# A graph layer on one core: other lags for the z steps that run between the tiles of the second pass

## The diff under test

The z steps named below take longer lags, in tiles: `times_w1` 2 instead of 1, `turn_z` 4 instead of 3, `turn_sq` 8 instead of 5, `low_z` and `split_sq` 7 instead of 6, `copy_sqt` 10 instead of 8. `add_second`, `make_z`, `square_z` and `copy_z` keep theirs. Round q = 14 (C - 2) keeps every lag that it had, and round 15 isn't placed by this function.

```diff
-        def z_at(m, lag):
+        def z_at(m, lag, late):
 
-            return [q for q in range(C - 1) if z_from[q] + lag == m]
+            return [q for q in range(C - 1) if z_from[q] + (late if q == C - 2 else lag) == m]
...
-                for q in z_at(m, 5):
+                for q in z_at(m, 5, 5):
                     square_z(q)
-                for q in z_at(m, 6):
+                for q in z_at(m, 6, 6):
                     copy_z(q)
-                for q in z_at(m, 8):
+                for q in z_at(m, 10, 8):
                     copy_sqt(q)
...
-                for q in z_at(m, 2):
+                for q in z_at(m, 2, 2):
                     add_second(q)
-                for q in z_at(m, 4):
+                for q in z_at(m, 4, 4):
                     make_z(q)
-                for q in z_at(m, 6):
+                for q in z_at(m, 7, 6):
                     low_z(q)
                     split_sq(q)
...
-                for q in z_at(m, 1):
+                for q in z_at(m, 2, 1):
                     times_w1(q)
-                for q in z_at(m, 3):
+                for q in z_at(m, 4, 3):
                     turn_z(q)
-                for q in z_at(m, 5):
+                for q in z_at(m, 8, 5):
                     turn_sq(q)
```

## What the kernel has to compute

```python
h = relu(layernorm(x))
d = 1 / sqrt(sum(A, axis=-1))
z = d[:, None] * (A @ (d[:, None] * h)) @ W1 + b1
z = leaky_relu(z, 0.1)
sq = sum(z * z, axis=-1)
d2 = maximum(sq[:, None] + sq[None, :] - 2 * (z @ z.T), 0)
S = exp(-sqrt(d2 + 1e-10) / 2)         # the 4 largest of each row are kept
A2 = S + A
d' = 1 / sqrt(sum(A2, axis=-1))
out = x + d'[:, None] * (A2 @ (d'[:, None] * h)) @ W2 + b2
```

## Where the time went without the edit

| | us |
|---|---|
| median of 3 runs | 2867.9 |
| the runs | 2858.12, 2867.9, 2868.42 |
| profiled execution, its own time | 2860.76 |
| its span in the trace | 2858.9 |
| busy: TensorE (PE) | 2594.7 (91%) |
| busy: VectorE (DVE) | 2510.4 (88%) |
| busy: ScalarE (ACT) | 1539.5 (54%) |
| busy: GpSimd (POOL) | 936.5 (33%) |

### Profiler output for the unedited kernel

How to read it: one execution, slowest core, us unless ns; L and a number is a source line. 1 busy time by engine, 2 the same in 40 slices (tenths; PEclk the granted TensorE clock), 3 DMA queues, 4 the chain that set the end, 5 groups by cost and what they waited for, 6 DMA issues and landing times. The chain is left out here.

```text
span 2858.9 us, 30044 instructions
## 1 busy us (share of the span) xinstructions
PE 2594.7 (91%) x10592; PEld 1800.5 (63%) x10592; DVE 2510.4 (88%) x1516; ACT 1539.5 (54%) x2292; POOL 936.5 (33%) x759
## 2 busy tenths in 40 slices
PE   1467899999999988898999999999999989999998
PEld 1234444444677766566777676777777757778887
DVE  7899999876788887999999999999999997788886
ACT  1211200001777766445666666666666647778886
POOL 0000000000000001002455555555555507888873
PEclk9678899999999999988999999999999999999999
DMA  9999999988798883001333333333233359999997
GB/s 402 421 421 419 422 418 418 382 338 296 280 340 329 325 302 137 14 0 57 105 123 109 115 114 117 107 107 128 100 125 102 118 174 378 374 367 395 399 393 271
DMA packets 152198, 710.66 MB, mean 249 GB/s; under 512 B 20688, under 2 KB 21072, under 8 KB 83440
## 3 DMA queue, kind: packets, MB, share of 16 engines
q1 hardware_dynamic: 137088, 671.15, 61.4%
q0 software_dynamic: 13264, 33.20, 3.4%
q10 hardware_dynamic: 1696, 4.39, 0.4%
HBM read 696.01 MB, written 12.60 MB: 248 GB/s over the span
## 5 line engine op out<-in xcount | busy, mean ns | idle before, releaser
L583 ACT ACTIVATE v<-zz 128x1024 f32<-128x1024 f32 x512 | 524.4, 1027 | 440.0 <-PE zz L1240 396.2
L766 POOL TENSOR_TENSOR itL<-ringS,itH 128x512 fp32r<-128x512 f32 x384 | 494.0, 1294 | 344.1 <-ACT itH L601 342.5
L1003 DVE MAX8 top<-v 128x8 f32<-128x8192 f32 x64 | 555.8, 8684 | 7.5 <-ACT v L583 7.4
L1009 DVE FIND_INDEX8 idx<-top,v 128x8 uint32<-128x8192 f32 x64 | 555.9, 8685 | 0.0
L1062 DVE TENSOR_TENSOR tL<-ringT,tH 128x1024 fp32r<-128x1024 f32 x300 | 370.8, 1275 | 95.2 <-ACT tH L659 90.8
L1238 PE MATMUL zz<-zTH 128*128 128x512 f32 x1024 | 436.2, 426 | 0.0
L1240 PE MATMUL zz<-zTH,zTL 128*128 128x512 f32 x1024 | 407.7, 398 | 0.0
L1239 PE MATMUL zz<-zTL,zTH 128*128 128x512 f32 x1024 | 405.5, 396 | 0.0
L829 POOL DMA_INDIRECT nbr<-hs_dram,I x256 | 343.6, 1342 | 92.2 <-issue 81.7
L927 DVE TENSOR_TENSOR sL<-v,sH 128x1024 fp32r<-128x1024 f32 x240 | 288.0, 1223 | 75.6 <-ACT sH L521 69.0
L659 ACT ACTIVATE tH<-ringT 128x1024 fp32r<-128x1024 f32 x300 | 309.8, 1055 | 81.1 <-PE ab L1305 32.3
(11 more groups left out here) (153 smaller groups left out, 3757.8 us busy)
## 6 DMA issues: line engine op xcount, KB each, us to landing
v<-adj_in SPq DMA_DIRECT2D x240, 1024.0 KB, 6.2
ringT<-adj_in SPq DMA_DIRECT2D x160, 1024.0 KB, 7.4
ring<-adj_in SPq DMA_DIRECT2D x120, 1024.0 KB, 14.7
ringS<-adj_in SPq DMA_DIRECT2D x384, 256.0 KB, 3.1
own_tile<-adj_in SPq DMA_DIRECT2D x16, 1024.0 KB, 11.3
v<-x_in ACTq DMA_DIRECT2D x8, 512.0 KB, 8.3
h_dram<-v POOLq DMA_DIRECT2D x8, 512.0 KB, 8.3
xr<-x_in SPq DMA_DIRECT2D x16, 256.0 KB, 6.1
```

The source lines that it names most:

```text
L583: act.activation(v[:, (t % 2) * N + p * ZP:(t % 2) * N + (p + 1) * ZP], zz[(t * NP + n) % 3][:, :], ACT.Copy).then_inc(v_copied, 1)
L766: pool.tensor_tensor(itL[:, i % HL], ringS[:, i % RS], itH[:, i % HL].bitcast(F32), ALU.subtract).then_inc(lo_ready, 1)
L1003: dve.max(top8[:, t % BLK], v[:, (t % 2) * N:(t % 2 + 1) * N]).then_inc(maxed, 1)
L1009: dve.max_index(idx8[:, t % BLK], top8[:, t % BLK], v[:, (t % 2) * N:(t % 2 + 1) * N]).then_inc(top_found, 1)
```

## A guess before measuring

TensorE was taken to set the second pass's pace, with 30.0 us of waits at z steps; less 4 us left and 2 us to VectorE, 24 us go: 2867.9 - 24 = 2844 us, range 2832 to 2859.

## On the chip

Faster: a run takes 1.1% less time than it did.

| | before | after |
|---|---|---|
| median of 5 runs, us | 2867.9 | 2835.3 |
| lowest to highest, us | 2858.1 to 2872.3 | 2824.6 to 2843.3 |
| ratio of the times | | 0.989, 95% interval 0.986 to 0.992 |
| span of the profiled execution, us | 2858.9 | 2835.9 |
| second pass in the trace: first tile matmul to the first matmul of the next stage, us | 724.2 to 1123.7: 399.5 | 723.8 to 1092.2: 368.4 |

The kernel became 1.1% faster: by the ratio about 31.5 us (23 to 40 us by its interval). The second pass alone is 31.1 us shorter, which is the gain as far as the interval tells. The two profiled executions differ by 23.0 us only, as the z z^T stage behind the pass took 1205.1 us in the one (1123.7 to 2328.8) and 1210.8 in the other (1092.2 to 2303.0), and what follows it 530.1 and 532.9 us.

A forecast was written before the change was run, and what follows sets the result against it.

The forecast's parts named there:

- TensorE is the bound and the waits go: Second pass: TensorE sets the pace; its 30.0 us of waits for zr, sqp and acc should vanish for the rounds that move.
- The sum, 24 us for 31.1: Whole kernel: 30 us of TensorE waits, less 4 us left and 2 us to VectorE, so 24 us gained.
- A tile of 2.9 us: Second pass: instructions leave TensorE every 0.24 us, so twelve matmuls take about 2.9 us, longer than the longest stall, 1.7 us.
- Busy time as headroom: Second pass, 800 to 840 us: TensorE is busy 37.72 of 40 us, VectorE 33.48 and ScalarE 29.09.
- Each step has a wait of its own, which one tile ends: TensorE's z steps: waits of 18.7 us for zr, 6.9 for sqp, 4.4 for acc; one more tile outlasts the longest stall.
- low_z and split_sq have several tiles of slack: Second pass: the later low_z and split_sq have several tiles of slack; no size given.
- Given back to VectorE, 2 us: Near the pass's end VectorE is busier than TensorE (34.54 against 33.23 us), so the wait moves there; 2 us off.
- Two rounds that keep their lags, 4 us left: Second pass: two of sixteen rounds keep the old lag and are left 4 of the 30 us of waits.
- Loads still fit: Second pass: DMA, 0.90 busy at 339 GB/s, must rise to about 0.95 and should still fit.
- The way to the slower side: Loads can't go faster, and later last rounds delay the next stage by up to two tiles: 2874 us; slower 0.04.

## Looking back

### Why the prediction was right, and where its sum was off

The main cause, outright: in the second pass TensorE set the pace, and the z steps between its tiles made it wait for VectorE. The change puts more of TensorE's own work between the steps, so that what they need is ready. The steps cost TensorE 58.4 us over the pass before and 25.7 us after, and the pass fell from 399.5 to 368.4 us, 31.1 us, which is the measured gain of the kernel (ratio 0.989, about 31.5 us). Of this, 30.3 us fall in the first 105 tiles, the long blocks 0 to 9, and 0.7 us in the last 15.

- **TensorE is the bound and the waits go:** right. Waits for zr, sqp and acc fell from 30.0 to 3.4 us, and from 800 to 840 us TensorE is now busy in 40.00 of 40 us. One more tile ahead of `turn_z` was enough: zr was ready 2.2 us before it was used.
- **The sum, 24 us for 31.1:** the term that was too small is the 30.0 us of idle time, with which the sum began. 23.8 us of these waits stood in the first 105 tiles, and there the change gained 30.3 us. A matmul's record lasts 0.39 us, but the next one starts 0.23 us after it, so idle time counted from the record's end leaves out 0.16 us of every wait. A further 0.06 to 0.11 us a wait is lost beyond that, for which the traces show no cause. `turn_z` showed 1.38 us idle and 0.35 us is its own work, but it cost 1.95. By starts a normal round fell by 2.99 us (4.18 to 1.19), by shown idle time the same round held 0.21 + 1.38 + 0.69 = 2.28 us. The waits of the weight loads, before the change, pointed that way, though too far (47.5 us for the three steps together):

```profile
PEld zz L1188 <- DVE zr L951: 24.9, 15, 2.1
...
PEld zz L1198 <- DVE sqp L974: 13.4, 13, 1.5
PEld zz L1179 <- DVE acc L936: 9.2, 11, 1.5
```

- **A tile of 2.9 us:** slightly off. It came from 167 instructions in 40 us, an average that holds the waits; the matmuls of a tile start 0.23 us apart, so a tile takes 2.8 us. Nothing hung on it, as the longest stall was 1.7.
- **Busy time as headroom:** before, TensorE was busy 37.72 of 40 us, which was read as possibly next to nothing left and by itself leaves 6%. Yet 180 instead of 167 instructions, 8% more, went through in the same time, and its weight loads rose by 9%, from 29.75 to 32.38 us. The Trainium skill, Perfetto Trace Analysis, Identifying the Most-Contended Engine, says that the busy share of matmuls is no good measure of how near the limit TensorE is, since they are pipelined, and to go by the share of peak arithmetic and the busy time of the weight loads. This trace agrees so far as the weight loads (9% more) followed the instructions (8%) more closely than the matmuls' busy time did (6%).
- **Each step has a wait of its own, which one tile ends:** this step was wrong. With `turn_z` alone moved, its cost fell by 1.6 us a round, but `turn_sq`, now one tile behind it, rose from 0.94 to 1.76, and the pass shrank by 5.5 us only. With `times_w1` alone moved, the pass shrank by 12.3 us, though its own waits were just 4.4: its 0.8 us of work came to stand where TensorE would have waited for zr. With the steps behind z alone moved it was 7.3 us. All but `times_w1` gave 20.2 us, where its parts alone give 12.8; `times_w1` and `turn_z` without the later steps gave 14.6, where theirs give 17.8. The three parts alone add up to 25.1 us and the whole gives 31.1, but in the first 105 tiles the two agree (30.4 and 30.3): there the gains and losses of the steps on each other cancel. The sum didn't suffer, as the change ends all three waits at once.
- **low_z and split_sq have several tiles of slack:** wrong near the end, where they make 2.7 of the 4.2 us in which tiles now wait for VectorE. `split_sq` writes the one buffer that the `turn_sq` of the round before still reads, and once it waited 1.8 us for it, which held up VectorE's half of a tile and TensorE behind it by 1.67 us, the longest of the new waits. And once the two steps, 1.1 us together, came right ahead of VectorE's half of a tile and of `add_second`, and TensorE waited 1.02 us for acc (0.30 us in both kernels that moved `times_w1` and left these two at 6 tiles). VectorE had no gap there:

```profile
1029.14 4.74 DVE L928 TENSOR_TENSOR sL<-v,sH 128x1024 fp32r<-128x1024 f32 x4 [0.45 <-ACT sH L522]
...
1033.80 0.68 DVE L962 TENSOR_TENSOR zTL<-zz,zTH 128x512 fp32r<-128x512 f32 x1
...
1034.80 0.17 DVE L975 SCALAR_TENSOR_TENSOR sqp<-sq,sqr 128x4 f32<-128x4 f32 x1
1034.88 2.36 DVE L928 TENSOR_TENSOR sL<-v,sH 128x1024 fp32r<-128x1024 f32 x2
...
1036.64 2.01 ACT L522 ACTIVATE sH<-v 128x1024 fp32r<-128x1024 f32 x2 [1.47 <-DMA v<-adj_in]
...
1037.15 0.68 DVE L937 TENSOR_TENSOR acc<-acc,ab 128x512 f32<-128x512 f32 x1
...
1037.89 0.50 PE L1162 MATMUL ab<-sH,hs_high 128*128 128x512 f32 x1 [1.02 <-DVE acc L937]
```

- **Given back to VectorE, 2 us:** right in kind, too small. New waits of tiles for VectorE take 3.2 + 1.0 = 4.2 us, 3.0 of them at the short blocks (0.26, 1.67 and 1.07 us), where VectorE is busier than TensorE (35.74 against 34.98 of 40 us). It ate up the gain there: the last 15 tiles took 58.3 us instead of 59.1.
- **Two rounds that keep their lags, 4 us left:** the number came out near by luck. It was two sixteenths of the 30 us, but the last round (15) runs in the next stage and has no part in them. Round 14 alone waits 3.4 us, 1.0 us more than its 2.4 before: its wait for acc grew from 1.01 to 2.02 us, behind 1.42 us in which ScalarE issued another round's stores. With the longer lags for this round too the pass took 365.3 us, 3.1 less, with no delay of the next stage.
- **Loads still fit:** right. From 800 to 840 us the DMA share came to 0.97, where 0.95 was forecast. Over 760 to 920 us, four stretches of 40 us, the mean share rose from 0.89 to 0.96 and the mean rate from about 336 to 364 GB/s, both by 8%, as TensorE's instructions did. ScalarE waited 9.7 us for loads in 15 waits, the longest 1.5, but no wait of TensorE follows from one: the 1.47 us at 1036.64 above ended while VectorE was at work on halves that were ready.
- **The way to the slower side** (loads can't go faster, and the later last rounds hold up the next stage) didn't come: the loads went 8% faster, and the next stage's first matmul follows the pass's last one at once.

What stays open: the pass with `times_w1` alone put back came out at 379.3 us, 4 us longer than its normal rounds would give. 1.2 us of this are the waits behind ScalarE's stores at two blocks, and about 1.6 us a fall of TensorE's granted clock; the rest lies in the last, short blocks, and what sets it there is not shown.

### What to carry to other kernels

Where one engine sets the pace and helpers' steps are woven between its tiles, count a step's cost from start to start of the pacing engine's instructions around it; its shown idle time came out a quarter too low here (2.28 us of 2.99 a round). The waits of one chain are not separate prices, even if their sum happens to fit: moving the step with the smallest wait bought most (12.3 us for a wait of 4.4), and moving the one with the largest bought least (5.5 us for 18.7) until the next step was moved with it. So move all of a chain's steps on the pacing engine together, and look at the shortest rounds for what then waits: the last 15 tiles of 120 gave 0.7 of the 31.1 us.

### What was unexpected of the hardware

A step that TensorE has to wait for costs more than its shown wait and its work: `times_w1` costs 0.81 us with no wait, and in the kernel before, at a shown wait of 0.21 us, 1.29; the 0.16 us by which a matmul's record outlasts the spacing explain part of the other 0.27, and about 0.1 us is left.

TensorE's granted clock fell at the end of the pass in four of the eight kernels, and in neither the kernel before nor the change. Where all but `times_w1` went later, TensorE had been busy 2.08 of 4 us (1084 to 1088 us), and from 1088 to 1090 us the clock was 0.50 of full speed, the 1.2 GHz level; tile matmuls started 0.43 us apart instead of 0.23, until about 1090.5 us. With `turn_z` alone, `times_w1` alone, and these two together moved, it fell likewise behind waits of 2.0 to 3.0 us, in the last case twice. Behind the change's longest wait, 2.02 us, it didn't fall.
